# Second query tile's exponentials written in place into PSUM, and the query copy moved between the exponentials

## The diff under test

The exponentials of tile 1 go back into the PSUM bank pair that held the scores, for all heads but the last; the rounding and the subtraction of the low part read them there. The next use of that bank pair (the scores two heads on) therefore waits for the low part and no more for the exponentials. On VectorE the low part of the head before comes ahead of `sum_output`. From the second head on, ScalarE copies the query between the exponentials of tile 1 and those of tile 0.

```diff
 def probs_rows_lo(h):
-                nc.vector.tensor_tensor(rows_lo[:, h % 2, :], probs[:, h % 2, 0:S], rows_hi[:, h % 2, :], ALU.subtract
+                nc.vector.tensor_tensor(rows_lo[:, h % 2, :], s_b[1][h % 2].rearrange("p a n -> p (a n)"),
+                                        rows_hi[:, h % 2, :], ALU.subtract
...
             for h in range(1, H):
                 whole_half(h)
                 masked_half(h, 1)
+                probs_rows_lo(h - 1)
                 if h >= 3:
                     sum_output(h - 3)
-                probs_rows_lo(h - 1)
                 masked_half(h, 0)
...
 def exps(h, i):
                 act.wait_ge(max_done[i], h + 1)
-                if h == 0:
+                if h == 0 and i == 0:
                     act.wait_ge(absorbed.c_products, absorbed.NG)
-                if h >= 2:
-                    act.wait_ge(*((pt_done, h - 1) if i == 0 else (rows_lo_done, h - 1)))
+                if h >= 2 and i == 0:
+                    act.wait_ge(pt_done, h - 1)
                 src = s_b[i][h % 2]
...
-                nc.scalar.activation(probs[:, h % 2, at].rearrange("p (a w) -> p a w", w=BANK), src, ACT.Exp,
+                dst = src if i == 1 and h < LAST else probs[:, h % 2, at].rearrange("p (a w) -> p a w", w=BANK)
+                nc.scalar.activation(dst, src, ACT.Exp,
...
 def probs_rows_hi(h):
-                nc.scalar.activation(rows_hi[:, h % 2, :], probs[:, h % 2, 0:S], ACT.Copy).then_inc(rows_hi_done, 1)
+                nc.scalar.activation(rows_hi[:, h % 2, :], s_b[1][h % 2].rearrange("p a n -> p (a n)"), ACT.Copy).then_inc(rows_hi_done, 1)
...
                     if h >= 1 and i == 0:
                         probs_hi(h - 1, GROUPS - 1)
+                        if h + 2 < H:
+                            copy_query(h + 2)
                     exps(h, i)
                 if h == 0:
                     absorbed.keep_outputs_hi(act, absorbed.NG - 1)
                 if h < LAST:
                     probs_rows_hi(h)
-                if h + 2 < H:
-                    copy_query(h + 2)
+                if h == 0:
+                    copy_query(2)
...
 def scores(h, i, halves=range(NOWN)):
                 if h >= 1 and i == 0:
                     pe.wait_ge(exp_done[0], h)
                 elif h >= 2:
-                    pe.wait_ge(exp_done[1], h - 1)
+                    pe.wait_ge(rows_lo_done, h - 1)
...
 def turn_probs(h, i):
                     if i == 1:
-                        pe.wait_ge(exp_done[1], h)
+                        pe.wait_ge(rows_lo_done, LAST)
```

## What the kernel has to compute

```python
scores = jnp.einsum('bhqd,bhkd->bhqk', q, k) * attn_scale
scores = jnp.where(causal[None, None], scores, -jnp.inf)
probs = jax.nn.softmax(scores, axis=-1)
out = jnp.einsum('bhqk,bhkd->bhqd', probs, v)
```

## The kernel as it stood

| | |
|---|---|
| Time, median of 3 (range) | 235.46 us (234.54 to 235.73) |
| Profiled execution: its time, and the span of its slowest core | 235.05 us, 233.3 us |
| Busy over the span: TensorE, VectorE, ScalarE, GpSimd | 91%, 69%, 55%, 43% |
| L1385, VectorE's low part of tile 1, 128x1024 | x15, mean 1346 ns |
| L1546, ScalarE's high part (rounding) of tile 1, 128x1024 | x15, mean 1047 ns |
| L1527, ScalarE's exponentials, both tiles | x32, mean 903 ns |
| L1282, GpSimd's low part of the query, 128x256 | x14, mean 1097 ns |

### Its profile

The page is one execution under the profiler, slowest core; times in us unless marked ns, Lnnn a source line. Parts: engine busy times, 40 slices in busy tenths (PEclk is TensorE's granted clock), DMA queues, the critical chain, the costliest instruction groups (busy, mean ns, idle before and its releaser), DMA issues.

```text
span 233.3 us, 4534 instructions; the slowest of 8 cores (231.3 to 233.3 us)
## 1 busy us (share of the span) xinstructions
PE 211.2 (91%) x1595; PEld 180.4 (77%) x1595; DVE 161.6 (69%) x409; ACT 129.3 (55%) x270; POOL 101.1 (43%) x156
## 2 busy tenths in 40 slices
PE   6399999798999999999998978898898987989895
PEld 5289988596899888897885856787776875889794
DVE  2366313896486457667797598999998999875353
ACT  2344765545435322354563787878879787743351
POOL 3146598460020004401757268567786685311100
PEclk9889999999999999999999999999999999999999
DMA  5997883002984000000000045574576463800001
GB/s 101 277 255 163 177 194 66 1 3 64 276 212 169 0 3 0 1 0 4 0 0 3 1 99 129 117 112 103 122 84 144 94 138 90 129 13 0 0 3 45
DMA packets 54775, 19.78 MB, mean 85 GB/s; under 512 B 44384, under 2 KB 54752, under 8 KB 54752
## 3 DMA queue, kind: packets, MB, share of 16 engines
q1 hardware_dynamic: 54752, 19.49, 37.0%
HBM read 11.36 MB, written 0.26 MB: 50 GB/s over the span
## 4 chain that ended last, share of the span: by engine, by line
PE 25%; DVE 10%; POOL 7%; ACT 5%; issue 5%; DMA 1%; POOLq 0%; DVEq 0%; ACTq 0%
PE pair L1660 6%; DVE wide L1385 5%; POOL b_kq L1282 4%; PE one L1694 4%; PE pair L1096 3%; ACT wide L1546 3%; PE pair L1754 2%; PE pair L1611 2%; PE one L759 2%; PE one L1105 2%; DVE pair L1369 2%; POOL b_kq L1280 2%; PE pair L772 1%; DMA b_p_lo<-wide 1%; ACT b_q_raw L1516 1%
## 5 line engine op out<-in xcount | busy, mean ns | idle before, releaser
L1660 PE MATMUL pair<-b_kq 128*128 128x512 f32 x144 | 41.0, 410 | 7.7 <-POOL b_kq L1282 7.3
L1527 ACT ACTIVATE wide<-pair,b_neg_max 128x512 f32<-128x512 f32 (+1 forms) x32 | 28.9, 903 | 15.2 <-DVE b_neg_max L1369 14.6
L1660 PEld LDWEIGHTS pair<-b_kq 128*128 128x128 f32 x144 | 24.6, 188 | 13.3 <-POOL b_kq L1282 9.1
L165 POOL TENSOR_TENSOR ln_var_eps<-ln_mv,eps 128x1 f32<-128x1 f32 (+3 forms) x13 | 2.7, 206 | 61.3 <-DVE ln_mv L158 61.2
L1385 DVE TENSOR_TENSOR wide<-wide 128x1024 f16<-128x1024 f32 x15 | 20.2, 1346 | 0.0
L1694 PEld LDWEIGHTS one<-b_v,b_p_hi 128*128 128x128 f16 x192 | 16.4, 98 | 4.7 <-issue 4.7
L1694 PE MATMUL one<-b_v,b_p_hi 128*128 128x128 f16 x192 | 18.6, 221 | 0.7 <-DMA b_p_lo<-wide 0.7
L1694 PE MATMUL one<-b_v,b_p_lo 128*128 128x64 f16 x192 | 18.0, 193 | 0.0
L967 PE MATMUL pair<-f_xt_hi,gu_hi 128*128 128x512 f32 x44 | 17.6, 400 | 0.3 <-ACT f_xt_hi L923 0.3
L930 ACT ACTIVATE f_gate<-pair,gate_s 128x512 f32<-128x512 f32 (+1 forms) x12 | 8.3, 689 | 16.8 <-PE pair L967 16.7
L967 PE MATMUL pair<-f_xt_hi,gu_lo 128*128 128x512 f32 x44 | 17.4, 395 | 0.0
(11 more groups left out here) (219 smaller groups left out, 620.4 us busy)
## 6 DMA issues: line engine op xcount, KB each, us to landing
wide<-in_w_proj SPq DMA_DIRECT2D x1, 2048.0 KB, 15.1
wide<-in_w_dq_nope_t SPq DMA_DIRECT2D x1, 1536.0 KB, 9.7
x_res<-in_x SPq DMA_DIRECT2D x3, 256.0 KB, 8.0
wide<-in_gate_t SPq DMA_DIRECT2D x2, 320.0 KB, 5.7
wide<-in_up_t SPq DMA_DIRECT2D x2, 320.0 KB, 4.3
wide<-in_down_t SPq DMA_DIRECT2D x1, 640.0 KB, 6.1
w_dk<-in_w_dk_nope_t SPq DMA_DIRECT2D x1, 512.0 KB, 9.0
w_dv<-in_w_dv_t SPq DMA_DIRECT2D x1, 512.0 KB, 9.1
```

What stands on the lines that cost most here:

```text
L1527: nc.scalar.activation(probs[:, h % 2, at].rearrange("p (a w) -> p a w", w=BANK), src, ACT.Exp, scale=-1.0, bias=neg_max[:, h % 2, i:i + 1 ...
L1660: mm = nc.tensor.matmul(s_b[i][h % 2][:, a, :], q[:, h % 2, own], keys[:, a * CH:(a + 1) * CH], start=(n == 0), stop=(n == len(terms) - 1))
```

## Timing with the edit

Change in run time: -2.8%.

The changed kernel takes 229.08 us, median of 6 runs, against 235.59 us of 6 runs of the kernel before; the ratio is 0.9721, with a 95% interval of 0.9697 to 0.9746. That is 6.5 us faster. The profiled execution took 229.09 us, with a span of 227.4 us on its slowest core.

What follows compares the result with a forecast made beforehand. The prediction took TensorE's 4.28 us or VectorE's sequence, about 4.33 a head, as the floor. Gains of 4.9 (12 heads), 0.4 (start) and 0.3 (end) took 235.5 less 5.6 to 229.9 us, 8 times in 10 between 228.0 and 232.6.

Steps and rivals of the forecast that it cites:

- two-head rhythm of 9.48 us: Attention stage: two heads take 9.48 us, 4.74 a head; in the second TensorE waits for the query of two heads ahead.
- Two cuts: Query wait: copy ahead of second exponentials and rounding, subtraction reading PSUM; query ready over 2 us before TensorE wants it.
- The floor: Per head: TensorE's 4.28 us or VectorE's own sequence, 4.33, about 0.1 less if PSUM subtraction costs two 512-element steps.
- TensorE's 4.28: Attention stage: TensorE alone needs 4.28 us a head, read from a head in which it has no idle time.
- The start of the stage: Start of the attention stage: about 0.4 us gained, where the same query chain ends the wait.
- The end of the stage: End of the attention stage: 0.3 us gained, because the last transpose starts earlier.
- 4.9 us for the twelve heads: Heads from 141 to 198 us: about 4.33 us each in place of 4.74 gives 4.9 us.
- The new wait of the score products for the low part: Score products wait for low part of two heads back: no cost, subtraction ending about 0.3 us earlier than 164.47.
- The way to slower: ScalarE: copy waits for its query product, delays second exponentials 0.47 us a head; 238.7 us; slower by over 0.5%: 0.05.

## Review

### Why the prediction was right

The forecast was 229.9 us (228.0 to 232.6), and the measured time is 229.08 us against 235.59. Direction and size held, and one of its terms had the wrong sign.

**The main cause.** The gain is the end of the two-head rhythm of 9.48 us, in which every second head waited for a query that came late from GpSimd; heads now take 4.24 us each, and 12 of them save 5.89 us. The largest single part is PSUM in place of SBUF for the exponentials of the second tile, and with it one operand of VectorE's subtraction. With both inputs in SBUF, the subtraction and GpSimd's instructions held each other up: GpSimd's low part of the query took 1.59 us in place of 0.74. With one in PSUM they run side by side (0.73 and 1.22 us, overlapping in the changed kernel; with PSUM alone the low part of the query itself takes 0.74 beside the subtraction). PSUM alone, with the copy and the order of VectorE left as they were, gave 230.57 us against 235.50 of the kernel before. It is not the only way out of the rhythm: with the operand put back into SBUF, and nothing else changed, the changed kernel took 230.82 us, which is 1.8 more and still 4.2 below the kernel before. The parts overlap, and their gains don't add up.

The Trainium skill, page "SBUF — State Buffer", section "Who interferes with whom", says that a VectorE instruction with two SBUF inputs contends with a GpSimd instruction that reads SBUF, and one with at most one SBUF input, outside the 2-port performance modes, does not. The traces agree: with the operand in SBUF the same GpSimd instruction beside the subtraction took 1.79 us, against 0.73 with it in PSUM.

**Two cuts.** The prediction said that the copy's new place and the PSUM source both cut the wait for the query. Both do take the query off the path, but they don't add up. With the copy put back and all else kept, the kernel took 229.12 us, the same; the query is then ready 0.09 us before its use in place of 2.1 us. The copy alone, without PSUM, gave 232.45 us against 235.06. So beside PSUM and the new order the moved copy gives slack and no time.

**The floor.** The prediction took 4.33 us a head, with about 0.1 less if the subtraction from PSUM cost two of VectorE's 512-element steps of 0.60 us in place of 1.22; two such steps are 1.20, which would be 0.02 less and not 0.1. Measured: 4.24. The term was 0.09 us a head too high, which is 1.1 us over 12 heads. The subtraction's 1.30 us in that head of the kernel before was not its own cost: it lay beside GpSimd's low part of the query, and from SBUF, undisturbed, it takes 1.22 us, as from PSUM, and the head takes 4.24 there too. So PSUM doesn't make the subtraction itself shorter.

**TensorE's 4.28.** The prediction took 4.28 us a head as TensorE's own need. It was no lower bound: the same products now fill 4.24 us without idle time. VectorE's sequence takes the same 4.24, so the two engines are level, and which of them sets the pace is not shown.

**The start of the stage.** The prediction gave it 0.4 us. From head 1 to head 3 the gain is 0.83, on average over the cores. The 0.42 us ahead of head 1 on the two profiled cores is no gain of the change: averaged over all cores it is 0.00.

**The end of the stage, the step that failed.** The prediction gave it 0.3 us of gain because the last transpose would start earlier. It costs time: 0.33 us averaged over the eight cores (34.83 to 35.16 us from the last head's first reduction to the end of the span), and 1.22 on the two profiled cores, whose choice makes up most of that. The last subtraction does end earlier, 2.72 us after that reduction in place of 3.29. But the transposes that follow land late. On the profiled core the issue of the low part's transpose waits for that of the high part, 0.50 us after the subtraction (0.01 before), and lands after 3.65 us in place of 2.74. On six of the other cores the end waits for the low part's transpose of one head earlier, which lands after 5.40 to 5.83 us, and in the kernel before only two cores do so. The faster heads put the transposes closer together; that this is why they take longer was not tried.

**Luck.** The sum had 4.9 us for the twelve heads (5.87 measured), 0.4 for the start (0.83) and 0.3 for the end (-0.33). The end's error of 0.6 us hid part of the other two, so the total of 5.6 us came closer to the measured 6.5 than its terms did.

**The new wait of the score products for the low part.** It was forecast to cost nothing, because the subtraction comes ahead of `sum_output`; true in the changed kernel, where it ends about 0.2 us before the products start. With PSUM and the old place of the copy, the old order of VectorE costs: 230.57 us against 229.12, as the products, the values, the sum and the subtraction then form a ring of 4.40 us.

**The way to slower.** In it the moved copy held up the second exponentials by 0.47 us a head, which would have given 238.7 us. They start at 161.59, 0.03 us after VectorE's result of 161.56. The copy fits into the gap that was there.

### What to carry to other kernels

- Before you shorten a chain, look at instructions of one form with two durations. Here GpSimd's took 0.74 or 1.59 us and VectorE's 1.22 to 1.46, and each long one lay over one of the other engine. Moving the operand to PSUM alone gave 4.9 us, and moving an instruction alone 2.6.
- When a change has several parts that lift the same wait, test each one taken away: the copy's move looked like the point of the change and its absence cost nothing.
- When the heads get faster, price the last transfers again: at 4.24 us a head six of eight cores ended on a transpose that took over 5 us to land, at 4.74 two. And read such an end on all cores: the two slowest ones alone showed a loss of 1.22 us, the mean 0.33.

### What the runs showed of the hardware that was not expected

- Who starts first decides the rhythm, and it can hold. In one execution, with the subtraction's inputs both in SBUF, core 2 ran its heads at 4.24 us with VectorE ahead by 0.03 us, and core 6 at 4.56 with GpSimd ahead by 0.28, eight heads in a row. As the time is that of the slowest core, this may be why the kernels with that operand scattered more (230.03 to 231.44, and 230.06 to 232.69 with the copy alone); that was argued, not shown, and in the one profile of the copy alone all eight cores ran the same alternation of 4.24 and 4.55.
- The instruction that waits ends late by what is left of the other. With the copy alone GpSimd ended at 164.50 and the subtraction at 165.59, 1.09 later, in place of 1.22 after its own start; with the low part read from SBUF the subtraction of core 2 ended at 156.81 and GpSimd's instruction at 157.41, 0.60 later, in place of 0.73 after its start. The Trainium skill, page "SBUF — State Buffer", section "SBUF: two separate sides", says that the port pair the two engines share is an exclusive lock: whichever of a VectorE instruction with two SBUF inputs and a GpSimd instruction that reads SBUF starts first has it for the whole instruction, and the other blocks fully. These rows agree, but for 0.13 us in each.
- 1024 elements subtracted by VectorE take 1.22 us both with the float32 operand in PSUM and, undisturbed, with it in SBUF; ScalarE's rounding of 1024 elements takes 1.02 us from PSUM and 1.05 from SBUF.
